# The first spiking layer's update of an image in three VectorE instructions over six blocks instead of six over two halves

## What was changed

For the 14 groups with the usual places, the update of an image is one piece over all six blocks: that of the first image in slot 6 of the first iteration, that of the second image in slot 0 of the second. The last three groups keep the two halves. The counter of finished halves goes up by two with a joined piece.

```diff
@@ -40,7 +40,7 @@
 
 HIGH_AT, LOW_AT = (-1, 7), (-1, 8)
 LIF1_AT = ((0, 1), (0, 3), (0, 4))
-CHAIN_AT = (((0, 4), (0, 7)), ((0, 6), (1, 0)))
+CHAIN_AT = ((0, 6), (1, 0))
 LIF2_AT = ((1, 0), (1, 4))
 SECOND_AT = ((1, 1), (1, 6))
 
@@ -65,7 +65,7 @@
     def put(kind, at, place, piece):
         plan[kind].setdefault((at + place[0], place[1]), []).append(piece)
 
-    usual = dict(high=HIGH_AT, low=LOW_AT, lif1=LIF1_AT, chain=CHAIN_AT, lif2=LIF2_AT, second=SECOND_AT)
+    usual = dict(high=HIGH_AT, low=LOW_AT, lif1=LIF1_AT, lif2=LIF2_AT, second=SECOND_AT)
     for q, (first, count) in enumerate(groups):
         from_last = q - (len(groups) - len(LAST_PLACES))
 
@@ -75,8 +75,11 @@
         for unit in range(blocks // blocks_per_unit(count, blocks // 2)):
             put("lif1", at, places["lif1"][unit], (q, unit))
         for n in range(count):
-            for h in range(2):
-                put("chain", at, places["chain"][h][n], (q, h, n))
+            if from_last < 0:
+                put("chain", at, CHAIN_AT[n], (q, 0, 2, n))
+            else:
+                for h in range(2):
+                    put("chain", at, places["chain"][h][n], (q, h, h + 1, n))
             put("lif2", at, places["lif2"][n], (q, n))
             put("second", at, places["second"][n], (q, n))
     return plan
@@ -801,22 +804,24 @@
                 nc.vector.tensor_tensor(x1[:, tiles, :], f2_out[p % 2], xs[t % ROW_RING][:, tiles, :], ALU.add)\
                     .then_inc(x1_ready, 1)
 
-            def chain_potentials(q, h, n):
-                units = -(-HALF_M * (h + 1) // blocks_per_unit(groups[q][1], HALF_M))
+            def chain_potentials(q, begin, end, n):
+                units = -(-HALF_M * end // blocks_per_unit(groups[q][1], HALF_M))
                 dve.wait_ge(u1_ready, units_before[q] + units)
-                need(f"chain {h}")
-                blocks = slice(HALF_M * h, HALF_M * h + HALF_M)
+                for h in range(begin, end):
+                    need(f"chain {h}")
+                blocks = slice(HALF_M * begin, HALF_M * end)
                 u, v = u1[:, blocks, n, :], v1[:, blocks, :]
-                land(f"u1 {h}", nc.vector.scalar_tensor_tensor(u, v, 0.5, u, ALU.mult, ALU.add))
-
-            def chain_spikes(q, h, n):
+                land(f"u1 {begin}", nc.vector.scalar_tensor_tensor(u, v, 0.5, u, ALU.mult, ALU.add))
+
+            def chain_spikes(q, begin, end, n):
 
                 dve.wait_ge(lif2_done, lif2_before[q])
-                need(f"u1 {h}")
-                blocks = slice(HALF_M * h, HALF_M * h + HALF_M)
+                need(f"u1 {begin}")
+                blocks = slice(HALF_M * begin, HALF_M * end)
                 u, v = u1[:, blocks, n, :], v1[:, blocks, :]
-                land(f"chain {h}", nc.vector.scalar_tensor_tensor(v, u, 1.0, u, ALU.is_lt, ALU.mult))
-                nc.vector.tensor_scalar(spikes[:, blocks, n, :], u, 1.0, None, ALU.is_ge).then_inc(chain_done, 1)
+                land(f"chain {begin}", nc.vector.scalar_tensor_tensor(v, u, 1.0, u, ALU.is_lt, ALU.mult))
+                landed[f"chain {end - 1}"] = landed[f"chain {begin}"]
+                nc.vector.tensor_scalar(spikes[:, blocks, n, :], u, 1.0, None, ALU.is_ge).then_inc(chain_done, end - begin)
 
             def second_carry(q, n):
 
```

## The computation

```python
def lif_multistep(x):                       # x: (image, token, feature)
    def step(v, xt):
        v = v + (xt - (v - V_RESET)) / TAU  # TAU 2, V_RESET 0
        s = heaviside(v - V_TH)             # V_TH 1
        v = V_RESET * s + v * (1.0 - s)
        return (v, s)
    ...
def _L1_conv_ref(x, W1, b1, W2, b2):        # W1: 768 x 192, W2: 192 x 768
    h = einsum('tbnd,hd->tbnh', x, W1) + b1
    s1 = lif_multistep(h)                   # the first spiking layer, the one changed
    y = einsum('tbnh,dh->tbnd', s1, W2) + b2
    return lif_multistep(y)

x = x + _L0_conv_ref(_gn(x), ...)           # group norm, top 2 of 4 experts, 1024 tokens an image
x = x + _L1_conv_ref(_gn(x), ...)           # group norm, two spiking layers over the images
```

## The kernel as it stood

| | before |
|---|---|
| median of 3 runs | 599.99 us (598.73 to 602.35) |
| profiled execution, its slowest core (core 7) | 601.0 us span |
| all cores, spans | 593.2 to 601.0 us |
| TensorE busy | 558.7 us (93%) |
| VectorE busy | 546.2 us (91%) |
| ScalarE busy | 367.3 us (61%) |
| GpSimd busy | 310.6 us (52%) |
| potentials (L810), 64 of 128x384 | 39.0 us, 613 ns each |
| resets (L818), 64 of 128x384 | 39.5 us, 618 ns each |
| spikes (L819), 64 of 128x384 | 32.0 us, 501 ns each |

### Its profile

The page is one execution under the profiler, slowest core; times in us unless marked ns, Lnnn a source line. Parts: engine busy times, 40 slices in busy tenths (PEclk is TensorE's granted clock), DMA queues, the critical chain, the costliest instruction groups (busy, mean ns, idle before and its releaser), DMA issues.

```text
span 601.0 us, 12033 instructions; the slowest of 8 cores (593.2 to 601.0 us)
## 1 busy us (share of the span) xinstructions
PE 558.7 (93%) x3614; PEld 535.9 (89%) x3614; DVE 546.2 (91%) x1863; ACT 367.3 (61%) x976; POOL 310.6 (52%) x492
## 2 busy tenths in 40 slices
PE   6779999999999999999989999999999999999985
PEld 6779998998989899898989899898989989899884
DVE  7558899999999999999999999999999999979875
ACT  2547764756767475766657476666747666675621
POOL 1337753666545355664535566554546665455410
PEclk8979999999999999999999999999999999999968
DMA  8913333333133343413333342323434331121000
GB/s 203 244 49 107 106 105 107 119 106 94 36 97 118 105 121 105 117 51 79 100 105 119 106 118 71 85 72 105 120 106 119 93 94 42 52 67 61 7 8 20
DMA packets 15739, 56.15 MB, mean 93 GB/s; under 512 B 2743, under 2 KB 8252, under 8 KB 12604
## 3 DMA queue, kind: packets, MB, share of 16 engines
q1 hardware_dynamic: 15676, 55.40, 32.4%
HBM read 52.25 MB, written 3.15 MB: 92 GB/s over the span
## 4 chain that ended last, share of the span: by engine, by line
issue 39%; POOL 35%; POOLq 13%; PE 5%; SPq 3%; DMA 2%; DVE 2%; ACT 0%; DVEq 0%; ACTq 0%
POOL mixed L978 21%; POOLq L942 13%; POOL halves L989 6%; POOL halves L992 5%; DMA xT<-x_cols 2%; PE f_ps L424 2%; SPq L310 2%; POOL shift L964 1%; POOL shift L956 1%; PE lif_ps L439 1%; PE t_ps L447 1%; SPq L299 0%; POOL w_parts L972 0%; SPq L289 0%; DVE bn L636 0%
## 5 line engine op out<-in xcount | busy, mean ns | idle before, releaser
L978 POOL TENSOR_TENSOR mixed<-gelu,mixed 128x192 f32<-128x192 f32 x256 | 136.6, 566 | 15.7 <-DVE mixed L788 15.3
L339 PE MATMUL f_ps<-fc_w,xT 96*128 96x196 f32 x512 | 128.9, 332 | 9.2 <-ACT gelu L510 7.2
L379 PE MATMUL f_ps<-fc_main,hT_main 128*128 128x192 f32 x512 | 130.6, 336 | 3.2 <-DVE x L801 2.9
L962 POOL TENSOR_TENSOR rstd<-var,minus_half 128x2 f32<-128x2 f32 x32 | 27.6, 864 | 202.0 <-DVE var L718 202.0
L341 PE MATMUL f_ps<-fc_w,xT 97*128 97x196 f32 x512 | 126.9, 328 | 0.0
L380 PE MATMUL f_ps<-fc_tail,hT_tail 68*128 68x192 f32 x512 | 126.4, 328 | 0.0
L339 PEld LDWEIGHTS f_ps<-fc_w,xT 96*128 96x128 f32 x512 | 89.4, 190 | 14.4 <-ACT gelu L510 12.1
L379 PEld LDWEIGHTS f_ps<-fc_main,hT_main 128*128 128x128 f32 x512 | 85.5, 191 | 6.9 <-issue 6.1
L380 PEld LDWEIGHTS f_ps<-fc_tail,hT_tail 68*128 68x128 f32 x512 | 91.6, 192 | 0.0
L341 PEld LDWEIGHTS f_ps<-fc_w,xT 97*128 97x128 f32 x512 | 91.0, 189 | 0.0
L636 DVE BATCH_NORM_STATS2 bn<-xT 96x6 f32<-96x512 f32 x128 | 79.8, 675 | 7.4 <-DMA xT<-x_cols 7.4
(11 more groups left out here) (108 smaller groups left out, 1166.6 us busy)
## 6 DMA issues: line engine op xcount, KB each, us to landing
xT<-x_cols SPq DMA_DIRECT2D x32, 768.0 KB, 7.4
xs<-x_rows SPq DMA_DIRECT2D x32, 768.0 KB, 4.7
out<-result SPq DMA_DIRECT2D x32, 96.0 KB, 4.3
w_raw<-w_t SPq DMA_DIRECT2D x1, 576.0 KB
u<-w_t SPq DMA_DIRECT2D x1, 384.0 KB
u<-w_t SPq DMA_DIRECT2D x2, 192.0 KB
fc_w<-fc_cat SPq DMA_DIRECT2D x2, 73.5 KB
fc_main<-fc_rows SPq DMA_DIRECT2D x1, 96.0 KB
```

The lines of the kernel that those rows point to most:

```text
L339: nc.tensor.matmul(f1_out[p % 2][:, a, :], cols[0:CUT, 0, tile], fc1_w[0:CUT, 0, :], start=True, stop=False)
L379: nc.tensor.matmul(f2_out[p % 2][:, a, :], hT_main[:, tile], fc2_main[:], start=True, stop=False)
L978: last = nc.gpsimd.tensor_tensor(mixed[i % 2][:, j, 0:C].rearrange("p (e u) -> p e u", e=E), gelu[i % 2][:, j, :].rearrange("p (e u) -> p ...
```

## Forecast, written ahead of the run

The prediction took VectorE as the limit behind slot 6's residual: 0.61 + 0.99 - 1.45 gives 0.15 us more per pair, about 2 us over 14 pairs, up to 4 with GpSimd; hence 602 us, range 595 to 606.

## On the chip

The edit cost 1.5% of the run time.

The changed kernel is slower: 609.69 us (608.59 to 611.67, 4 runs) against 599.99 us for the kernel before (598.73 to 602.35, 3 runs), measured alongside; the ratio is 1.015, with a 95% interval of 1.011 to 1.019, or some 9 us.

A forecast was written before the change was run, and what follows sets the result against it.

The forecast's parts named there:

- VectorE sets the pace where the change acts, and TensorE stops for it once in the second iteration of a pair: VectorE runs almost without pause; TensorE, nearly as full, waits once, when the second image's second layer needs the sums.
- The gain of slot 4 mostly becomes a longer wait for TensorE: Slot 4's leaving half (1.3 us) and slot 6's wider potential (0.4) lie ahead of the residual waiting for TensorE.
- Behind the residual of slot 6 VectorE is the limit until it hands the next group to the first layer: From slot 6's residual through slots 7 and 0, VectorE's added and removed work counts: 0.15 us more per pair.
- The terms of the sum, +0.61 for slot 6, -1.45 for slot 7, +0.99 for slot 0: VectorE time per pair: slot 6 adds 0.38 + 0.23, slot 7 loses 0.65 and 0.80, slot 0 adds 0.38 + 0.38 + 0.23.
- The other side, 592 us, if VectorE's savings all count: TensorE's waits in slots 4 and 5 shrink, all 8 us saved count; faster by over 0.5% had chance 0.2.
- 0.23 for the spikes: Estimated VectorE time that the second half adds to a joined spikes instruction; 0.38 us for potential or reset.

## Looking back

### Why the prediction was wrong

The main cause of the slowdown is that half of the first image's update was moved out of slot 4 into slot 6. With the second image's update joined in both cases, the kernel took 593.49 us with the first image's halves in slots 4 and 6 and 606.96 us with both, still as narrow instructions, in slot 6 (ratios 0.987 and 1.009 to the kernel before). In slot 4 the half stands ahead of a wait of VectorE for TensorE, and it is done at 294.11 us in the kernel before, where GpSimd had been idle for 5.71 us up to 293.34 and its mix, the eight instructions that add up the experts' outputs, starts at 294.82. In slot 6 it stands behind that wait and beside that mix. There it delays both engines: with the narrow halves moved, VectorE's reset and spikes behind the wait took 2.43 us instead of 1.44, and GpSimd's mix took 5.13 us instead of 4.37.

Point by point, in the order of the forecast of 602 us, range 595 to 606:

- *VectorE sets the pace where the change acts, and TensorE stops for it once in the second iteration of a pair.* The first part is right for the kernel before (367.7 us busy of 380 between 120 and 500 us), but VectorE's busy time there fell to 348.6 us in the changed kernel while the time rose. The second part was a misreading: besides the 0.32 us at 307.64, TensorE waited for VectorE 0.55 us at 311.24 and 0.26 us at 313.68.
- *The gain of slot 4 mostly becomes a longer wait for TensorE.* Right. In the pair after the one shown, the waits ahead of the residuals of slots 5 and 6 are 0.41 + 0.42 us instead of 0.56 for the second alone, and from the VectorE sum that releases the second image's second layer to the next residual of slot 6 it is 331.04 - 307.95 = 23.09 us after, 330.58 - 307.25 = 23.33 before: only 0.24 of the 1.3 us count.
- *Behind the residual of slot 6 VectorE is the limit until it hands the next group to the first layer.* This is the step that failed. GpSimd, which adds up the eight tiles of the residual output for VectorE's sums over halves in slot 0, is as late as VectorE there. Already before the change its last addition ended at 304.10 us and the sums began at 304.13, but it had been idle 1.36 us for the last residual. In the changed kernel that residual came 1.82 us earlier, but GpSimd's mix ended 0.86 us later, its first two additions took 2.69 us together instead of 1.99, and VectorE waited 1.16 us for GpSimd in slot 0. That wait appears in no term of the forecast.
- *The terms of the sum, +0.61 for slot 6, -1.45 for slot 7, +0.99 for slot 0.* By start to start: slot 6 +0.11 (2.30 us from residual to the end of the spikes, 2.19 before); slot 7 and the start of slot 8 -1.93, since a small variance instruction also went from 0.84 to 0.36 us; slot 0 ahead of the wait +0.71, the potential alone taking 1.31 instead of 0.57; behind it +0.54. Without the wait the sum is -0.57 us, so VectorE itself gained more than the forecast allowed; with the 1.16 it is +0.59, where the forecast had +0.15.
- *The other side, 592 us, if VectorE's savings all count.* It did not come in the changed kernel. The 593.49 us of the kernel with only the second image joined lie near it, but with only half of the joins.

The two parts don't add up. The second image's part alone is 8 us or so faster, the first image's part alone 7 us slower, and together they are some 9 us slower, not near zero. By the forecast's terms the parts are -0.46 and +0.61 us a pair, and alone they measured -0.63 and +0.60. For the first image that agreement is luck: in that kernel VectorE's own work from the residual of slot 6 to the sums over halves was 0.60 us shorter than before (7.76 against 8.36), and the same wait of 1.16 us for GpSimd made the time. With GpSimd as the limit, also emptying slot 7 of 1.45 us brought the sums over halves only 0.51 us earlier (8.92 to 8.41 us after the residual), and the longer reset and spikes of slot 0 took that back.

Width's share in slot 6 is not clear of noise: the joined update gave 1.015 and two narrow halves 1.009, with intervals that touch (1.0109 to 1.0192; 1.0055 to 1.0117). Against the two narrow halves, the joined update saves VectorE time and lengthens GpSimd's mix, from 5.13 us to 5.66 in most pairs. And moving the joined spikes of slot 0 ahead of the wait for GpSimd brought 601.09 us, the time of the kernel before, not less, since they then took 1.27 us beside GpSimd instead of 0.47. Of the 9 us, 6.3 stand in the steady pairs; what made the rest was not settled.

### What to carry to other kernels

Before work of an engine is shortened or moved, look for the next wait on its path whose releaser would become the limit. Here VectorE's sums began 0.03 us after GpSimd's last addition before the change, so whatever VectorE saved ahead of them could count only as far as GpSimd came earlier too, and GpSimd's slack was its 1.36 us of idle time. Work that stood ahead of a wait, with the neighbour engine mostly idle, was nearly free in this kernel (0.24 of 1.3 us came back when it left), and joining it with work elsewhere took that place away. The best kernel measured, 593.49 us, joined the second image's update alone and left the first image's half in slot 4. Where VectorE and GpSimd both work from SBUF, price the move by what stands beside it on the other engine as well.

### What was not expected of the hardware

Twice the width costs very different amounts by operation. Read from VectorE's rows that are not lengthened, reset went from 0.55 to 0.95 us for 384 elements more (0.40), the spikes from 0.41 to 0.55 (0.14). The forecast had estimated 0.23 for the spikes. The Trainium skill ("VectorE: DVE Perf Modes", section "Mode 2×_2P — use both read ports for one tensor") says that an operation with one tensor input, like the spikes, may use both read ports even in fp32 and then goes at twice the rate. The rows agree in direction, but 384 elements in 0.14 us against 0.40 is nearer three times, and here the measurement decides.

The hold between the engines goes in both directions. The mix of eight GpSimd instructions took 3.98 us in the other iteration of a pair, where no update of the first layer stands beside it, 4.68 us beside narrow ones before the change, 5.66 us in most pairs of the changed kernel, and 6.72 us where a joined and a narrow update stood beside it. In return, VectorE's joined spikes took 1.27 us from start to start beside GpSimd's last addition, and 0.47 behind it.

A longer wait of TensorE went with a lower clock. With both images' updates narrow at the new places, TensorE waited 2.26 us for the same VectorE sum for which it had waited 0.32 before the change, and in nine of twelve pairs the granted clock had a mean below full speed. In the pair looked at, it was 0.50 from 284.5 to 287.5 us, the lower level of 1.2 GHz, soon after the wait that ended at 283.48. Pairs that kept the 2.4 GHz level took 35.9 us, most of the others 36.8. Some pairs with the same wait kept the clock, so what decides it stays open.
